# A two-layer graph convolution on one core: sums with two moving operands into two planes, own rows added on TensorE, turns in the slot's banks

### Which function is being tuned?

```python
def conv(x, W1, W2, src, dst, n):
    deg_out = clip(segment_sum(ones, src, n), 1.0)
    deg_in = clip(segment_sum(ones, dst, n), 1.0)
    norm = rsqrt(deg_out[src] * deg_in[dst])
    h_src, h_dst = x[src], x[dst]
    msg = (h_src @ W1 + h_src * h_dst @ W2) * norm[:, None]
    return x @ W1 + segment_sum(msg, dst, n)

h = relu(conv(x, W1_1, W2_1, src, dst, n))
h = conv(h, W1_2, W2_2, src, dst, n)
out = layernorm(x + h)
```

### What does the change do?

The low two parts of a row now lie side by side, so that one matmul of 128 moving columns adds both into two planes of the sum (64 features by 2), and a second of 64 columns adds the high part to plane 0. The own rows are added by fp32 matmuls with the identity. ScalarE scales both planes into a tile in SBUF, VectorE adds the planes there (join) and makes the products directly after it, ahead of the next batch's selections. A sum takes two banks, the turns go into the sum's own banks, and the product with the weights has one bank in place of two. In layer 0 ScalarE does a group's ReLU ahead of the next scaling. The own rows are scaled a step earlier. Of the units of the recount, layer 0 takes four in six steps (before two) and layer 1 three (before five), and TensorE counts a unit one step later, ahead of the turns.

```diff
-COUNT_STEPS = [(0, 3), (0, 1, 2, 3, 4)]
+COUNT_STEPS = [(0, 1, 3, 4), (0, 2, 4)]
...
         hot_l, hot_t, lane16 = sb("hot_l", [P, P, 8], F16), sb("hot_t", [P, 8, TILES], F16), sb("lane16", [P, CHUNKS], F16)
-        own = sb("own", [P, 2, GN, D])
+        own, scaled = sb("own", [P, 2, GN, D]), sb("scaled", [P, GN, D, 2])
         uv, uvt = sb("uv", [P, 2, GN, 2, D]), sb("uvt", [P, 2, GN, P])
         y = sb("y", [P, 4, GN, (THREE, D)[l]])
...
-        p_sum = [ps(f"sum{i}", [P, GN, D]) for i in range(BANKS)]
-        p_out = [ps(f"out{i}", [P, GN, D]) for i in range(2)]
-        p_turn = [ps(f"turn{i}", [P, 4, P]) for i in range(2)]
+        p_sum = [ps(f"sum{i}", [P, GN, D, 2]) for i in range(BANKS)]
...
+        def pair_of(b, n):
+
+            return yr[:, b % 2, 0:n].rearrange("p c d q -> p c (d q)").bitcast(BF16).rearrange("p c (d h) -> p c d h", h=4)
+
+        def parts(b, i):
             if l == 0:
-                return tops(yr[:, b % 2]), tops(rest[:, b % 2]), lo[:, b % 2]
+                a = pair_of(b, 8)[:, i]
+                return a[:, :, 2:4], a[:, :, 1]
             first, left = first_and_rest(rows[:, b % RING])
-            return first, halves(left)[:, :, :, 1], halves(left)[:, :, :, 0]
+            return halves(left)[:, i], first[:, i]
...
+
+            return p_sum[g % BANKS][:, :, :, :].rearrange("p t d q -> p t (d q)")
+
+        def flat_of(a):
+
+            return a[:, :, :, :].rearrange("p t d q -> p t (d q)")
...
+                            until(uvt_made, g - BANKS + 1, turn, STEPS_A_ROUND)
+                    if c == 4 and l == 0:
+                        pe.wait_ge(k.lanes_back, AHEAD + 1)
                     for n, t in enumerate(band(c)):
                         g = GROUP_OF[t]
-                        first = c == BEGINS[g] and t == GROUP[g][0]
-                        for q, part in enumerate(parts(b)):
-                            last = nc.tensor.matmul(p_sum[g % BANKS][:, t - GROUP[g][0], :], sel[:, b % 2, i, n * P:(n + 1) * P], part[:, i],
-                                                    start=first and q == 0, stop=q == 2, skip_group_check=True)
+                        at = t - GROUP[g][0]
+                        opens = c == t and at % 4 == 0
+                        into = p_sum[g % BANKS][:, at]
+                        low_parts, high_part = parts(b, i)
+                        nc.tensor.matmul(into, sel[:, b % 2, i, n * P:(n + 1) * P], low_parts, start=opens, stop=False, skip_group_check=True)
+                        last = nc.tensor.matmul(into[:, :, 0], sel[:, b % 2, i, n * P:(n + 1) * P], high_part, start=False, stop=True, skip_group_check=True)
                     if i == BATCH[b] - 1 or i % HALF_BATCH == HALF_BATCH - 1:
                         last.then_inc(summed, 1)
                     if b in LOOKUPS and i < 3:
                         meet(LOOKUPS[b], 5 + i)
+
+            def add_own_rows(g, turn=None):
+                if g > g0:
+                    pe.wait_ge(own_end_made, g - g0)
+                    own_rows = at_end(own_end, g)
+                else:
+                    until(own_made, g + 1, turn, STEPS_A_ROUND)
+                    own_rows = own[:, g % 2, 0:wide(g)]
+                for h in range(0, wide(g), 4):
+                    n = min(4, wide(g) - h)
+                    last = nc.tensor.matmul(p_sum[g % BANKS][:, h:h + n, :, 0], k.ident[:, :], own_rows[:, h:h + n], start=False, stop=True, skip_group_check=True)
+                last.then_inc(own_added, 1)
...
             def multiply(g, turn=None):
                 until(uvt_made, g + 1, turn, STEPS_A_ROUND)
-                if g in (g2, g3):
-                    pe.wait_ge(uv_made, g)
-                elif g >= 2:
-                    until(y_made if l == 0 else centred, g - 1, turn, STEPS_A_ROUND)
+                if g and g not in (g1, g2, g3):
+                    until(flat_made if l == 0 else centred, g, turn, STEPS_A_ROUND)
...
             def turn_over(g, turn=None):
                 until(uv_made, g + 1, turn, STEPS_A_ROUND)
-                if g:
-                    until(uvt_made, g - 1 if g in (g2, g3) else g, turn, STEPS_A_ROUND)
                 for n in range(wide(g)):
-                    last = nc.tensor.transpose(turn_bank(g, n)[:, n % 4, :], uv[:, g % 2, n].rearrange("p a d -> p (a d)"), k.ident[:, :])
+                    last = nc.tensor.transpose(turn_bank(g)[:, n, :], uv[:, g % 2, n].rearrange("p a d -> p (a d)"), k.ident[:, :])
                 last.then_inc(turned, 1)
...
                 add_up(s, turn)
+                add_own_rows(s, turn)
+                if s - 1 in COUNT_AT[l] and s - 1 != COUNT_FIRST:
+                    count(COUNT_AT[l][s - 1], turn)
                 for g in ended(s - 1):
                     turn_over(g, turn)
                 for g in ended(s - 2):
                     multiply(g, turn)
-                if s in COUNT_AT[l]:
-                    count(COUNT_AT[l][s], turn)
+                if s == COUNT_FIRST and l == 0:
+                    count(COUNT_AT[l][s])
...
             add_up(b0)
+            add_own_rows(g1)
+            turn_over(g0)
             multiply(g0 - 1)
-            turn_over(g0)
             add_up(b1)
+            add_own_rows(g2)
             add_up(b2)
+            add_own_rows(g3)
             turn_over(g1)
...
             def scale(g):
                 a, b = GROUP[g]
-                act.wait_ge(sums_made, g + 1)
+                act.wait_ge(own_added, g + 1)
+                done(act, uv_made, g)
                 for t in range(a, b):
-                    last = A(p_sum[g % BANKS][:, t - a, :], p_sum[g % BANKS][:, t - a, :], ACT.Copy, scale=k.xh[:, t, D:ROW])
+                    last = A(flat_of(scaled)[:, t - a, :], turn_bank(g)[:, t - a, :], ACT.Copy, scale=k.xh[:, t, D:ROW])
                 last.then_inc(scaled_made, 1)
...
             def relu(g):
                 a, b = GROUP[g]
                 w, bank = b - a, out_bank(g)
+                first, left = first_and_rest(y[:, g % 4, 0:w])
                 if g in END_GROUPS:
                     act.wait_ge(flat_made, g + 1)
+                    done(act, stored[g % 4], 16 * (g // 4))
                     from_rows = tops(flat[:, g % 2, 0:w])
                 else:
                     act.wait_ge(multiplied, g + 1)
                     A(k.xh[:, a:b, 0:D], bank[:, 0:w, :], ACT.Relu).then_inc(hidden_made, 1)
-                    act.wait_ge(hidden_made, g + 1)
+                    done(act, stored[g % 4], 16 * (g // 4))
                     for t in range(a, b):
-                        last = A(bank[:, t - a, :], bank[:, t - a, :], ACT.Relu, scale=k.xh[:, t, D:ROW])
+                        last = A(left[:, t - a, :], bank[:, t - a, :], ACT.Relu, scale=k.xh[:, t, D:ROW])
                     last.then_inc(flat_made, 1)
                     act.wait_ge(flat_made, g + 1)
-                    from_rows = bank[:, 0:w]
-                done(act, stored[g % 4], 16 * (g // 4))
-                A(first_and_rest(y[:, g % 4, 0:w])[0], from_rows, ACT.Copy).then_inc(high_made, 1)
+                    from_rows = left
+                A(first, from_rows, ACT.Copy).then_inc(high_made, 1)
...
                 for g in ended(s - 2):
                     turned_back(g)
-                if l == 1:
+                if l == 0:
+                    for g in ended(s - 3):
+                        relu(g)
+                else:
...
                     for g in ended(s - 5):
                         deviate(g)
                 for g in ended(s - 1):
                     scale(g)
-                for g in ended(s):
-                    add_own(g)
+                for g in ended(s + 1):
+                    if g <= g0:
+                        add_own(g)
                 if s in OWN_AT:
                     add_own_end(OWN_AT[s])
-                if l == 0:
-                    for g in ended(s - 3):
-                        relu(g)
...
                         normalize(g)
                 if s in LOOKUPS:
                     act.wait_ge(k.found, s + 2)
                     A(root_up[:, :], k.degree[:, 8 * LOOKUPS[s]:8 * LOOKUPS[s] + 8], ACT.Sqrt).then_inc(k.root_found, 1)
             turned_back(g0 - 1)
+            if l == 0:
...
+                made, words = pair_of(b, n), yr[:, j, 0:n]
+                V.tensor_tensor(words[:, :, :, 0], rows[:, b % RING, 0:n, 0:D], rows[:, b % RING, 0:n, D:ROW].to_broadcast([P, n, D]), ALU.mult).then_inc(rows_scaled, 1)
                 pick_next(1)
                 dve.wait_ge(rows_scaled, b + 1)
-                high = yr[:, j, 0:n].rearrange("p c d -> p (c d)")
-                V.tensor_tensor(rest[:, j, 0:n].rearrange("p c d -> p (c d)"), high, top(high), ALU.subtract).then_inc(rest_made, 1)
+                V.tensor_tensor(words[:, :, :, 1], words[:, :, :, 0], made[:, :, :, 1], ALU.subtract).then_inc(rest_made, 1)
                 pick_next(2)
                 dve.wait_ge(rest_made, b + 1)
```

(124 more changed lines are left out.)

### What did one profiled run look like?

One profiled execution on the slowest core, in us unless ns is written; L12 is line 12 of the kernel. 1 busy time (PEld: TensorE's weight loads), 2 busy tenths in 40 slices (PEclk: granted clock), 3 DMA queues, 4 the chain that ended last, 5 costly groups with the idle time before them and its releaser, 6 DMA issues. The chain is left out here.

```text
span 1133.8 us, 33831 instructions
## 1 busy us (share of the span) xinstructions
PE 790.3 (70%) x13162; PEld 737.4 (65%) x13162; DVE 973.0 (86%) x2390; ACT 741.1 (65%) x2763; POOL 814.0 (72%) x813
## 2 busy tenths in 40 slices
PE   0688567888788676676773667776767677766775
PEld 0587356777788666676773566776657676666665
DVE  8889888999999677778773569999998999898996
ACT  2312236989999776676771457777767776776774
POOL 8277775777777777777745777777777777777770
PEclk9999778989989888988885689989998999999995
DMA  9997112322222222222223134435434444344443
GB/s 209 198 295 285 36 27 45 82 69 68 79 80 79 55 68 66 54 68 68 67 73 82 42 73 91 98 79 116 95 81 90 94 95 94 77 93 95 94 84 61
DMA packets 148692, 105.09 MB, mean 93 GB/s; under 512 B 115768, under 2 KB 128760, under 8 KB 147836
## 3 DMA queue, kind: packets, MB, share of 16 engines
q1 hardware_dynamic: 123176, 71.17, 23.2%
q0 software_dynamic: 25216, 32.50, 15.7%
q10 hardware_dynamic: 212, 0.42, 0.1%
HBM read 58.92 MB, written 45.11 MB: 92 GB/s over the span
## 5 line engine op out<-in xcount | busy, mean ns | idle before, releaser
L849 POOL DMA_INDIRECT c_rows<-table,k_row_i x394 | 380.2, 965 | 142.0 <-issue 118.9
L849 POOL DMA_INDIRECT k_rows<-table,k_row_i x346 | 351.0, 1014 | 112.0 <-issue 102.1
L981 ACT ACTIVATE c_sum<-c_sum,k_xh 128x64 f32<-128x64 f32 x762 | 163.8, 307 | 168.3 <-DVE c_sum L1205 167.0
L882 PE MATMUL c_sum<-c_rows,c_sel 128*128 128x64 bf16 x4701 | 172.1, 204 | 123.5 <-DVE c_rows L1156 123.5
L882 PEld LDWEIGHTS c_sum<-c_rows,c_sel 128*128 128x128 bf16 x4701 | 167.1, 105 | 136.6 <-issue 134.9
L1146 DVE TENSOR_SCALAR c_sel<-k_place,k_grid 128x512 bf16<-128x512 f16 (+1 forms) x788 | 245.5, 380 | 0.0
L882 PE MATMUL c_sum<-c_yr,c_sel 128*128 128x64 bf16 x1567 | 177.0, 205 | 53.2 <-DVE c_lo L1176 53.2
L882 PEld LDWEIGHTS c_sum<-c_yr,c_sel 128*128 128x128 bf16 x1567 | 159.2, 107 | 59.8 <-issue 57.2
L968 ACT ACTIVATE c_own<-k_xh 128x64 f32<-128x64 f32 x762 | 195.2, 387 | 0.0
L908 PE MATMUL c_out<-k_wcat,c_uvt 128*128 128x64 f32 x1516 | 184.9, 276 | 0.0
L908 PEld LDWEIGHTS c_out<-k_wcat,c_uvt 128*128 128x128 f32 x1516 | 181.7, 197 | 0.0
(11 more groups left out here) (210 smaller groups left out, 1289.8 us busy)
## 6 DMA issues: line engine op xcount, KB each, us to landing
table<-c_y SPq DMA_DIRECT2D x47, 384.0 KB
out<-c_y SPq DMA_DIRECT2D x47, 256.0 KB
c_res<-in_x SPq DMA_DIRECT2D x46, 256.0 KB
table<-k_xh SPq DMA_DIRECT2D x4, 1820.0 KB
c_rows<-table,k_row_i POOLq DMA_INDIRECT x394
k_rows<-table,k_row_i POOLq DMA_INDIRECT x346
table<-k_xh SPq DMA_DIRECT2D x1, 3575.0 KB
table<-k_xh SPq DMA_DIRECT2D x1, 1040.0 KB
```

What stands on the lines that cost most here:

```text
L849: nc.gpsimd.indirect_dma_start(out=rows[:, b % RING, i], out_offset=None, in_=tables[l], in_offset=bass.IndirectOffsetOnAxis(ap=k.row_i[:, ...
L882: last = nc.tensor.matmul(p_sum[g % BANKS][:, t - GROUP[g][0], :], sel[:, b % 2, i, n * P:(n + 1) * P], part[:, i], start=first and q == 0 ...
L981: last = A(p_sum[g % BANKS][:, t - a, :], p_sum[g % BANKS][:, t - a, :], ACT.Copy, scale=k.xh[:, t, D:ROW])
```

### How long did it take before?

| | before |
|---|---|
| time, median of 3 | 1132.79 us |
| the profiled execution: time, span | 1135.38 us, 1133.8 us |
| mean granted TensorE clock | 0.903 |
| PE busy | 790.3 us (70%) |
| DVE busy | 973.0 us (86%) |
| ACT busy | 741.1 us (65%) |
| POOL busy | 814.0 us (72%) |
| gathers, layer 0: 346 | 351.0 us busy, 112.0 idle before them, 102.1 of it issue |
| gathers, layer 1: 394 | 380.2 us busy, 142.0 idle before them, 118.9 of it issue |

### Faster or slower?

The edit cost 23.0% of the run time.

The changed kernel took 1392.54 us against 1132.53 us of the kernel before in the same comparison: ratio 1.2301, 95% interval 1.2274 to 1.2327, 260 us slower. The forecast was 1195 us with a range of 1140 to 1235: the right side, a quarter of the size. The profiled execution spans 1393.8 us.

The account below looks back on a forecast made before the run. The prediction took a one-step loop through VectorE, TensorE and ScalarE to bound layer 0, and join's wait for scaling to slow layer 1: 1132.8 + 48 + 14 = 1195 us, range 1140 to 1235.

Parts of the forecast that it names:

- Gathers paced both layers: Both layers, kernel before: GpSimd's gathers set the pace, 10.0 us per batch of eight, so fewer TensorE matmuls buy nothing.
- A loop of join, products, turns, multiply, ReLU and scaling: Layer 0: the new order closes a one-step loop across VectorE, TensorE and ScalarE, 9.9 us long.
- The loop takes 9.9 us, 10.3 with handovers and counting, 48 us in all: Layer 0, steps 6 to 47: 41 steps take 422 us instead of 374, 48 more.
- the 0.4 us for all that stands ahead of the turns: Layer 0 loop: handovers and counting ahead of the turn bring 9.9 us to some 10.3.
- Layer 1 costs 0.3 us more a step: Layer 1: join waits for a 2 us scaling that waits for VectorE's previous step; 14 us in all.
- The first six steps of layer 0: Layer 0 before step 6: the forecast's sum has no term for them.
- The strongest way to the other side: Both layers: the loop overlaps so well that gathers still pace, only drains shorten: 1128 us; chance of over 0.2% faster 0.12.
- the drains: Drains: gain or lose a microsecond or two; in the rival case they get shorter, with smaller sums on TensorE.

Follow-up runs that it names:

- three narrow matmuls: Changed kernel with each sum by three 64-column matmuls in place of one of 128 and one of 64: 1494.72 us, ratio 1.3087.
- planes apart: Changed kernel, all its orders kept, with the two planes of sum and scaled tile behind each other instead of interleaved: 1386.61 us, ratio 1.2186.

### Why the forecast had the side right and the size wrong

The main cause of the 260 us is the new order of the work, with the recount's new units and place second. With VectorE's selections back ahead of the products and ScalarE's ReLU back behind the scaling, and all else changed, the kernel took 1.062 of the time before instead of 1.230; with the recount's units and place back as well, 1.007 (1147.28 against 1136.85 us). What is left of the change, two wide matmuls for three, the own rows on TensorE and the turns in the sum's banks among it, costs those 0.7% together. The recount's units and place were put back only on top of the other order; what they cost in the changed order was not tried, so how the 260 us part between order and recount holds for this sequence alone.

*Gathers paced both layers, so less work on TensorE would buy nothing.* Right as far as the trace shows: once a layer's gathers had begun, GpSimd waited 9.9 us in all for sums. But the work did not get less: 64 matmuls of the sum took 3.99 us in layer 0 at full clock, where 96 had taken 3.05, and the own rows 1.1 us more. That extra is hidden once order and recount are undone, and holds the steps up while they stand.

*A loop of join, products, turns, multiply, ReLU and scaling closes in layer 0.* It does, link for link, but by the trace it set the pace in 15 of the 41 steps only (next point). In the changed kernel VectorE waited 129.9 us between steps 6 and 47 of layer 0 for the scaling, and undoing the ReLU's place alone took 58 us off that stretch.

*The loop takes 9.9 us, 10.3 with handovers and counting, 48 us in all.* This is the step that failed; the 41 steps took 13.1 us each, 163 us more than before. ReLU (2.9 us), scaling (2.15) and VectorE's three passes (2.0) were sized right. What failed are the 0.4 us for all that stands ahead of the turns. TensorE works in order, and its sums, own rows and recount come first: products done at 447.46 us were turned only from 451.01, a wait of 3.6 us, and in 28 of the 41 steps the turns stood behind such work.

So TensorE's earlier work, and VectorE's selections, one-hot matrices and split ahead of it, come into the loop, which then spans more than one step. Where two steps in a row have a unit of the recount, a second loop closes that the forecast did not have: one-hot matrices, split, sums, own rows, recount, and then the next one-hot matrices, which may not overwrite those still to be counted. From 424.74 to 437.85 us it took 13.1 us. If one follows layer 0 back from step 47 to step 6, from each piece of work to the one that it followed or waited for and that ended last, this chain leads through the sums of 26 steps (148 us), their own rows and recount (61 us), and through the ReLU of only 15.

The clock made these sums dearer still. In layer 0, 13 of the 41 ran wholly at a granted clock of 1.00 (2.4 GHz) and took 3.99 us, and the mean of all was 5.26; before, 30 of the 41 did. The mean granted clock from step 6 to 47 went from 0.92 to 0.78. Turns and multiply were hit too, 5.3 us for 2.8 behind a wait of 2.36 us, but at the low clock they make up only 6 us of that chain. The Trainium skill, "TensorE: Matmul & The Clock Gate", section "HAM oscillation — how this bites in real kernels", describes bursts that each start at the low clock since the waits between them let it fall. These rows agree in kind, though the waits of its example (about 3 to 5 us) are longer: after a stretch at 1.00 and that wait of 2.36 us, TensorE ran at 0.50 from 460.90 to 466.10, and eight turns took 1.97 us against 1.04.

*Layer 1 costs 0.3 us more a step, since a third of the steps lose their one-hot work.* Also mis-sized: 1.4 us a step, 67 us. The forecast had seen that the scaling waits for the end of VectorE's previous step, but not what else stands ahead of it in ScalarE's list: the copy of the turns, the square and the deviation. Timelines of VectorE, of TensorE and of ScalarE in layer 1 of the changed kernel:

```profile
1103.46 0.69 DVE L1233 TENSOR_TENSOR c_scaled<-c_scaled 128x512 f32<-128x512 f32 x1 [4.62 <-ACT c_scaled L1012]
...
1112.74 0.67 DVE L1312 TENSOR_REDUCE c_var<-c_sq 128x8 f32<-128x512 f32 x1
1113.33 0.72 DVE L1191 TENSOR_TENSOR c_rows<-c_rows 128x512 bf16<-128x512 f32 x1
1116.41 0.69 DVE L1233 TENSOR_TENSOR c_scaled<-c_scaled 128x512 f32<-128x512 f32 x1 [2.36 <-ACT c_scaled L1012]
```

```profile
1096.23 1.11 PE L914 MATMUL c_sum<-c_own,k_ident 128*128 128x256 f32 x4
1097.18 1.49 PE L921 MATMUL k_p_count<-c_hot_t,c_hot_l 128*128 128x392 f16 x8
1098.50 1.04 PE L940 MATMUL c_sum<-k_ident,c_uv 128*128 128x128 f32 x8
```

```profile
1099.58 1.08 ACT L1021 ACTIVATE c_uvt<-c_sum 128x512 f32<-128x512 f32 x2 [1.99 <-PE c_sum L940]
...
1113.50 0.63 ACT L1051 ACTIVATE c_sq<-c_z 128x512 f32<-128x512 f32 x1 [2.46 <-DVE c_var L1312]
1114.04 0.28 ACT L1055 ACTIVATE c_std<-c_var,k_eps 128x8 f32<-128x8 f32 x1
1114.23 2.15 ACT L1012 ACTIVATE c_scaled<-c_sum,k_xh 128x128 f32<-128x128 f32 x8
```

In the step that ends at 1116.41, with one-hot work, variance, square, deviation, scaling and join follow each other, and VectorE stands 2.36 us. In the step before, the 4.62 us have another reason: the copy waits for the turns, and these stand behind a sum of 6.16 us at a mean granted clock of 0.58, the own rows and the recount. In all VectorE waited 103.5 us for the scaling in the layer. With the selections alone put back ahead of the join, layer 1 took 490 us for 545, and 478 before.

*The first six steps of layer 0 were left out of the sum.* They took 92.5 us for 73.5, and 78.0 with both orders back: for the most part the same cause. The 6 us more between the layers are not: they stay with orders and recount put back (51.8 us), and their cause is open.

*The strongest way to the other side, overlap so good that gathers still pace.* It did not happen in the changed kernel. With orders and recount put back VectorE waited for little but gathers in both layers, yet the drains got no shorter, and the kernel was 0.7% slower, not faster.

### What carries over to other kernels?

When a change puts a wait between two engines inside a step, write out the closed loop, and with each link add what stands ahead of it in that engine's own list: the sum of the links' own durations (9.9 us here) is a lower bound and not the likeliest case (13.1). Look also for loops that span more than one step, and for those that close through a buffer that has to be read before it is written again, as the one-hot matrices here. Engines that begin to wait also lose what steady work gave them, so a TensorE link in a new loop is to be sized at either clock (here 3.99 us and up to 6.6 for the same sum). Work moved off a busy engine is worth nothing if the order that it needs takes away the overlap: here 155 us more work on TensorE cost 0.7%, and two moved lines most of 23%.

### What did the runs show of the hardware?

- A 64-column bf16 matmul that writes every second fp32 word of PSUM took nearly twice as long as one that writes neighbouring words: in layer 1, where the columns are read alike, 58 ns (96 in 5.52 us, three narrow matmuls) against 31 (96 in 2.97 us, the kernel before), both at a granted clock of 1.00. There, too, 32 pairs of 128 and 64 columns took 3.74 us into interleaved planes and 2.94 into planes apart. The Trainium skill, "TensorE: Matmul & The Clock Gate", section "Back-to-back issue gap", gives the gap by the number of moving columns and the clock, with no term for how the output lies; these runs differ, and they decide.
- How the moving columns lie counts as well: with planes apart the same 64 matmuls took 5.78 us in layer 0, where each column was read 8 bytes from the last, and 2.94 in layer 1, where the spacing was 4 bytes for the low parts and none for the high one, both at a granted clock of 1.00.
- A VectorE subtraction that writes every fourth bf16 took 1302 ns on average where the one ahead of it, of as many elements and written as every second fp32, took 694; before, with a dense bf16 output, it took 692.
